# Three unused 32-byte tiles in a two-way cross-attention kernel: where the operands of three matmul stages begin

## The chip, the core and the metric

The kernel runs on one NeuronCore of one Trainium2 chip. The metric is the device time of one execution in microseconds (us). Before the change the median of three runs is 262.44 us (262.28 to 263.31).

## The reference

For each of 64 sequences, `x` is 128x256, `ctx` (a) and `fside` (v) are 128x128:

```
def _cma(x1, x2, ...):                     # once for a, once for v
    x1n = _ln(x1, ln1_g, ln1_b); x2n = _ln(x2, ln2_g, ln2_b)
    q = x1n @ Wq + bq; k = x2n @ Wk + bk; v = x2n @ Wv + bv
    attn = softmax(einsum('bqe,bke->bqk', q, k) * scale)
    return einsum('bqk,bke->bqe', attn, v) @ Wo + bo
output = _cma(x, ctx, ...) + _cma(x, fside, ...) + x
return _ln(output, ln_g, ln_b) @ fc_W + fc_b + output
```

## The kernel before

**What is folded.** Once, at the start, the weights are multiplied together: M = Wq' Wk'^T scaled (tiles `m_hi`, `m_lo`), O = Wv' Wo' (`o_hi`, `o_lo`) and F, the folded last matrix (`f_hi`, `f_lo`). So the scores of a sequence are (M applied to the turned, normalised x) against the turned, normalised context, and no q, k or v is made. A "hi" tile is a matrix rounded to fp32r by a copy, and "lo" is what the rounding left. A product of two such matrices is three fp32r matmuls: hi by hi, hi by lo, lo by hi.

**A period.** The 64 sequences are worked on in 32 pairs, and every engine runs a loop of periods. TensorE's program is one list in a fixed order. In a period in the middle of the run, TensorE does, each for the pair whose turn it is:

| stage | lines | stationary operand | moving operand | instructions |
|---|---|---|---|---|
| yT, turning of yn | L850 | yn | ident | 4 transposes |
| pT, turning of attn | L829 | attn | ident | 4 transposes |
| xT, turning of xn | L912 | xn | ident | 4 transposes |
| s, scores | L898 | uT | mixed (cT for the first two pairs) | 4 fp32 matmuls, 8 records |
| ac, attention by context | L938 | cn | attnT | 4 fp32 matmuls, 8 records |
| u, M by turned x | L953, L954, L958 | m_hi, m_lo | xT_hi, xT_lo | 12 fp32r matmuls of 256 columns |
| y, ac by O | L968, L969, L973 | acT_hi, acT_lo | o_hi, o_lo | 12 fp32r matmuls of 256 columns |
| f, turned y by F | L867, L868, L880 | yT_hi, yT_lo | f_hi, f_lo | 12 fp32r matmuls of 256 columns |

The stationary operand is the weight load (PEld, 128 columns); the moving one streams through. An fp32 matmul of 128 columns shows as two records in the trace, an fp32r matmul as one. ScalarE takes each finished bank out of PSUM (`xT_hi` L436, `attnT` L441, `acT_hi` L460, `yT_hi` L431, `uT` L473), normalises x and y (L453, L480) and takes the exponentials (L466). VectorE makes the low parts (`xT_lo` L731, `acT_lo` L614, `yT_lo` L609), the maxima, the statistics, and adds the residuals. GpSimd makes the scalars of the norms (L341 to L349), the normalised context (`cn`, L358) and `attn` (L366). SyncE's queue loads, stores, and sends the turned context through DRAM (`turned` to `mixed`).

**Where tiles lie.** `sb(name, shape, dtype)` allocates an SBUF tile. Tiles follow one another in the order of the declarations, each beginning at the next multiple of 32 bytes of the partition. Nothing is ever freed. The addresses in the program before, as bytes past a multiple of 64 (all are multiples of 32):

| tiles | before | after |
|---|---|---|
| ident, wq, wkv, wo, wf | 0 | 0 |
| f2, q2T, k2T, v2T | 32 | 32 |
| m_hi, m_lo, o_hi, o_lo, f_hi, f_lo | 32 | 0 |
| x_ring, raw, cn, turned, mixed, y, stats | 32 | 0 |
| var_eps, power, mean_rstd, rstd, offset | 0 | 32 |
| xn, xT_hi, xT_lo, cT, uT, neg_max | 0 | 0 |
| exps, exp_sum | 32 | 32 |
| inv_sum | 0 | 0 |
| attn, attnT | 32 | 32 |
| acT_hi, acT_lo, yn, yT_hi, yT_lo, result | 32 | 0 |

Slices of the operands of u, y and f begin at multiples of 512 or 1,024 bytes within their tiles, so each slice has its tile's remainder.

Of the kernel before, what the change touches and what calls it, by code (L numbers as in the profile page):

```python
# [37 lines left out]
P = 128  # L38
# [7 lines left out]
def xattn_kernel(nc, x, ctx_in, fside, w_q, w_kv, w_o, fc_w, vector_cols, bias_rows, out):  # L46
# [20 lines left out]
    with es:  # L67
        def sb(name, shape, dt=FP32):
            return es.enter_context(nc.sbuf_tensor(name, shape, dt))
# [36 lines left out]
        q2T = sb("q2T", [P, 2, KE, DT])  # L106
        k2T = sb("k2T", [P, 2, KE, P])
        v2T = sb("v2T", [P, 2, KE, P])
        m_hi = sb("m_hi", [P, 2, KT, P], F32R)
        m_lo = sb("m_lo", [P, 2, KT, P], F32R)  # L110
        o_hi = sb("o_hi", [P, 2, DT], F32R)
# [17 lines left out]
        mean_rstd = sb("mean_rstd", [P, 2, 8])  # L129
        rstd = sb("rstd", [P, RING, 8])  # L130
        offset = sb("offset", [P, RING, 8])
        xn = sb("xn", [P, 2, 2, DT])
        xT_hi = [sb(f"xT_hi{s}", [P, KT, 2 * P], F32R) for s in range(2)]
        xT_lo = [sb(f"xT_lo{s}", [P, KT, 2 * P], F32R) for s in range(2)]
# [5 lines left out]
        inv_sum = sb("inv_sum", [P, 2, 4])  # L140
        attn = sb("attn", [P, 2, 4, P])
        attnT = sb("attnT", [P, 2, 4, P])
        acT_hi = [sb(f"acT_hi{s}", [P, 4, P], F32R) for s in range(2)]
        acT_lo = [sb(f"acT_lo{s}", [P, 4, P], F32R) for s in range(2)]
        yn = sb("yn", [P, 2, 2, DT])
# [884 lines left out]
```

How the kernel before makes its waits and increments, by code:

```python
        def wait_pairs(eng, semaphore, count):  # L197
            if count > 0:
                eng.wait_ge(semaphore, count)
# [62 lines left out]
            def write_blocks(p):  # L263
                sp.wait_ge(turned_ready, p + 1 - TURNED_ON_PE)
                if p - 2 >= TURNED_ON_PE:
                    sp.wait_ge(mixed_in[p % 2], mixes(p - 2))
                sp.dma_start(scratch[p % 2], turned[:, p % 2].rearrange("p j m c -> p j (m c)")).then_inc(written, 16)
# [1 line left out]
            def read_blocks(p):  # L270
                sp.wait_ge(written, 16 * (p + 1 - TURNED_ON_PE))
                wait_pairs(sp, s_done, p - 1)
                for j in range(4):
                    sp.dma_start(mixed[32 * j:32 * j + 32, p % 2].rearrange("p i m c -> p i (m c)"),
                                 scratch[p % 2, :, j, :].rearrange("(i p) n -> p i n", i=4)).then_inc(mixed_in[p % 2], 16)
# [1 line left out]
            def store(p):  # L278
                w = p % 2
                if is_last(p):
                    for b, ready in enumerate((out_first_ready, out_ready)):
                        sp.wait_ge(ready, 1 if b == 0 else PAIRS)
                        sp.dma_start(out[2 * PAIRS - 2 + b], result[:, w, b, :]).then_inc(stored[w], 16)
                else:
                    sp.wait_ge(out_ready, p + 1)
                    sp.dma_start(out_pairs[p], result[:, w, :, :]).then_inc(stored[w], 16)
# [75 lines left out]
            def normalise_attn(t):  # L362
                w = t % 2
                pool.wait_ge(inv_ready, t + 1)
                wait_pairs(pool, pT_done, t - 1)
```

## Time and profile before

| | |
|---|---|
| median of three runs | 262.44 us |
| the profiled execution, its own time | 262.48 us |
| its span, first to last instruction | 260.7 us |
| TensorE busy (PE / weight loads PEld) | 250.8 / 245.0 us |
| VectorE (DVE) / ScalarE (ACT) / GpSimd (POOL) busy | 218.3 / 201.2 / 174.2 us |
| granted TensorE clock, mean | 1.000 |
| moved by DMA | 43.19 MB |

"Busy" is the union of an engine's records. Records of TensorE overlap, because a matmul's record runs on while the next streams, so a duration there is not a price. The price of one matmul in a run of them is the distance from its start to the start of the next. The timeline merges neighbouring records of one line, with the start of the first and the count.

### The profile page before, as it was taken

To read this page: it belongs to the slowest core of one execution; us is meant where nothing else is said; L and a number is where in the kernel's file an instruction comes from. 1 tells how busy PE (TensorE), PEld (TensorE's weight loads), DVE (VectorE), ACT (ScalarE), POOL (GpSimd) and SP (SyncE) were. 2 spreads that over 40 slices of the span, in tenths; PEclk is the share of its full clock that TensorE was granted. 3 is DMA by queue.
4 is the path that set the end of the run, shared out by engine and by line. 5 is a ranking of instruction groups with operands and counts; after the bars stand their busy time and mean duration, and the time that the engine had idled before them with its cause. 6 is when DMAs were issued, how large, how long until landed. Compare 5 with 4: busy or idle time off the path is not lost.

```text
span 260.7 us, 6739 instructions
## 1 busy us (share of the span) xinstructions
PE 250.8 (96%) x2134; PEld 245.0 (94%) x2134; DVE 218.3 (84%) x415; ACT 201.2 (77%) x566; POOL 174.2 (67%) x359
## 2 busy tenths in 40 slices
PE   7699879999999999999999999999999999999995
PEld 7577879999999999999999999999999999999884
DVE  3576987888888999888888899988888889776784
ACT  3576788888888888988888888898888888887741
POOL 1598997677667767767766776777876776633240
PEclk9999999999999999999999999999999999999999
DMA  6975464566655566566655565556665543332104
GB/s 176 325 197 175 113 171 118 147 202 205 189 176 173 170 173 176 167 197 202 203 178 180 164 186 167 181 166 201 205 201 177 170 151 113 121 116 90 44 1 160
DMA packets 58501, 43.19 MB, mean 166 GB/s; under 512 B 4705, under 2 KB 54625, under 8 KB 58466
## 3 DMA queue, kind: packets, MB, share of 16 engines
q1 hardware_dynamic: 58466, 42.77, 54.5%
q8 instruction: 17, 0.28, 0.4%
q14 instruction: 18, 0.15, 0.2%
HBM read 26.49 MB, written 16.25 MB: 164 GB/s over the span
## 4 chain that ended last, share of the span: by engine, by line
PE 83%; POOL 7%; DVE 4%; DMA 2%; issue 1%; ACT 1%; SPq 1%; DVEq 0%; POOLq 0%
PE bank_s L898 10%; PE bank_ac L938 10%; PE bank_u L953 5%; PE bank_y L973 5%; PE bank_y L968 5%; PE bank_y L969 5%; PE bank_u L954 5%; PE bank_u L958 5%; PE bank_pT L829 5%; PE bank_xT L912 5%; PE bank_f L880 5%; PE bank_f L868 5%; PE bank_f L867 5%; PE bank_ac L850 5%; POOL cn L358 3%; POOL power L343 2%
## 5 line engine op out<-in xcount | busy, mean ns | idle before, releaser
L358 POOL TENSOR_SCALAR cn<-raw,rstd,offset 128x128 f32<-128x128 f32 x128 | 56.4, 459 | 3.2
L343 POOL TENSOR_TENSOR power<-var_eps,minus_half 128x8 f32<-128x8 f32 (+2 forms) x37 | 54.3, 1468 | 2.9
L366 POOL TENSOR_TENSOR attn<-exps,inv_sum 128x512 f32<-128x512 f32 x31 | 32.3, 1043 | 35.5 <-DVE inv_sum L620 35.5
L466 ACT ACTIVATE exps<-bank_s,neg_max 128x128 f32<-128x128 f32 x128 | 45.1, 373 | 1.0 <-DVE neg_max L604 1.0
L431 ACT ACTIVATE yT_hi<-bank_ac 128x512 fp32r<-128x512 f32 x28 | 16.7, 597 | 31.1 <-PE bank_ac L850 31.1
L453 ACT ACTIVATE xn<-x_ring,offset,rstd 128x256 f32<-128x256 f32 x64 | 35.1, 606 | 3.2 <-POOL offset L349 3.2
L480 ACT ACTIVATE yn<-y,offset,rstd 128x256 f32<-128x256 f32 x63 | 35.1, 622 | 2.3 <-POOL offset L349 2.3
L953 PE MATMUL bank_u<-xT_hi,m_hi 128*128 128x256 f32 x128 | 35.9, 303 | 0.0
L938 PE MATMUL bank_ac<-attnT,cn 128*128 128x128 f32 x256 | 34.0, 276 | 0.4 <-ACT attnT L441 0.4
L954 PE MATMUL bank_u<-xT_hi,m_lo 128*128 128x256 f32 x128 | 33.2, 281 | 0.0
L731 DVE TENSOR_TENSOR xT_lo<-bank_xT,xT_hi 128x512 fp32r<-128x512 f32 x32 | 22.1, 691 | 12.7 <-ACT xT_hi L436 12.6
L968 PE MATMUL bank_y<-o_hi,acT_hi 128*128 128x256 f32 x126 | 32.3, 280 | 0.2 <-ACT acT_hi L460 0.2
L969 PE MATMUL bank_y<-o_lo,acT_hi 128*128 128x256 f32 x126 | 32.1, 278 | 0.0
L898 PE MATMUL bank_s<-mixed,uT 128*128 128x128 f32 x240 | 31.8, 275 | 0.0
L938 PEld LDWEIGHTS bank_ac<-attnT,cn 128*128 128x128 f32 x256 | 31.1, 192 | 0.6 <-ACT attnT L441 0.6
L867 PE MATMUL bank_f<-f_hi,yT_hi 128*128 128x256 f32 x120 | 30.4, 278 | 0.0
L868 PE MATMUL bank_f<-f_lo,yT_hi 128*128 128x256 f32 x120 | 30.2, 276 | 0.0
L898 PEld LDWEIGHTS bank_s<-mixed,uT 128*128 128x128 f32 x240 | 29.2, 192 | 0.0
L609 DVE TENSOR_TENSOR yT_lo<-bank_ac,yT_hi 128x512 fp32r<-128x512 f32 x28 | 19.4, 692 | 10.3 <-ACT yT_hi L431 10.3
L466 ACT ACTIVATION_READ_ACCUMULATOR exps<-bank_s,neg_max 128x1 f32 x128 | 27.2, 212 | 0.0
L637 DVE BATCH_NORM_STATS2 stats<-x_ring 128x6 f32<-128x512 f32 x32 | 22.6, 707 | 3.7 <-DMA raw<-in_fside 3.6
L341 POOL TENSOR_TENSOR var_eps<-stats,counts_eps 128x8 f32<-128x8 f32 (+2 forms) x36 | 7.3, 204 | 27.4 <-DVE stats L673 19.7
(154 smaller groups left out, 705.2 us busy)
## 6 DMA issues: line engine op xcount, KB each, us to landing
x_ring<-in_x SPq DMA_DIRECT2D x32, 256.0 KB, 2.8
out<-result SPq DMA_DIRECT2D x31, 256.0 KB, 3.3
scratch<-turned SPq DMA_DIRECT2D x30, 256.0 KB, 2.1
mixed<-scratch SPq DMA_DIRECT2D x120, 64.0 KB, 2.8
raw<-in_ctx SPq DMA_DIRECT2D x32, 128.0 KB, 2.8
raw<-in_fside SPq DMA_DIRECT2D x32, 128.0 KB, 3.2
wq<-in_Wq SPq DMA_DIRECT2D x2, 256.0 KB, 3.1
wkv<-in_Wkv SPq DMA_DIRECT2D x2, 256.0 KB, 5.1
```

What stands on the lines that cost most here:

```text
L343: pool.tensor_tensor(power[:, w, cols], var_eps[:, w, cols], minus_half[:, cols], ALU.pow).then_inc(power_done, 1)
L358: last = pool.tensor_scalar(cn[:, p % CN_RING, a, b, :], raw[:, r, a, b, :], rstd[:, r, i:i + 1], offset[:, r, i:i + 1], ALU.mult, ALU.add)
L453: last = act.activation(xn[:, w, b, :], x_ring[:, (t + 2) % X_RING, b, :], ACT.Identity, bias=offset[:, r, b:b + 1], scale=rstd[:, r, b:b ...
L466: last = act.activation(exps[:, w, i, :], bank_s[:, i * P:(i + 1) * P], ACT.Exp, bias=neg_max[:, w, i:i + 1], accum_out=exp_sum[:, w, i:i ...
L867: pe.matmul(o, yT_hi[slot][:, k, b, :], f_hi[:, k, :], start=(k == 0), stop=False)
L868: pe.matmul(o, yT_hi[slot][:, k, b, :], f_lo[:, k, :], start=False, stop=False)
L898: last = pe.matmul(bank_s[:, at:at + P], uT[:, slot, a, b, :], cT_ab, start=True, stop=True)
L938: last = pe.matmul(bank_ac[:, i * P:(i + 1) * P], cn[:, (t - 1) % CN_RING, i // 2, i % 2, :], attnT[:, v, i, :], start=True, stop=True)
L953: pe.matmul(u, m_hi[:, a, k, :], xT_hi[v][:, k, :], start=(k == 0), stop=False)
L954: pe.matmul(u, m_lo[:, a, k, :], xT_hi[v][:, k, :], start=False, stop=False)
L968: pe.matmul(o, acT_hi[v][:, 2 * a + b, :], o_hi[:, a, :], start=(a == 0), stop=False)
L969: pe.matmul(o, acT_hi[v][:, 2 * a + b, :], o_lo[:, a, :], start=False, stop=False)
```

## The change

Three tiles that nothing reads or writes are declared, each of 8 fp32 values per partition, which is 32 bytes. No instruction, wait, loop or size of another tile is changed. What changes is the address of all that is declared after each of them: by 32 bytes from `m_hi` on, by 64 bytes from `xn` on, and by 96 bytes from `acT_hi0` on.

```
         v2T = sb("v2T", [P, 2, KE, P])
+        sb("space0", [P, 8])
         m_hi = sb("m_hi", [P, 2, KT, P], F32R)
...
         offset = sb("offset", [P, RING, 8])
+        sb("space1", [P, 8])
         xn = sb("xn", [P, 2, 2, DT])
...
         attnT = sb("attnT", [P, 2, 4, P])
+        sb("space2", [P, 8])
         acT_hi = [sb(f"acT_hi{s}", [P, 4, P], F32R) for s in range(2)]
```

## Rows read from the trace of the kernel before

**Rows 1.** The page, busy time by engine, and granted clock by slice.

```profile
PE 250.8 (96%) x2134; PEld 245.0 (94%) x2134; DVE 218.3 (84%) x415; ACT 201.2 (77%) x566; POOL 174.2 (67%) x359
PEclk9999999999999999999999999999999999999999
```

**Rows 2.** Windows: stretch, length, busy us (records) of each engine, clock, DMA.

```profile
120.00:180.00 60.00, 60.00 (x532) 60.00 (x531) 54.16 (x100) 49.85 (x141) 43.54 (x85) 1.00 0.61 185
246.00:261.00 15.00, 11.34 (x89) 10.28 (x88) 9.44 (x19) 5.20 (x10) 2.96 (x10) 1.00 0.21 71
```

**Rows 3.** Waits from 45 to 235 us: total, times, longest.

```profile
ACT yT_hi L431 <- PE bank_ac L850: 29.6, 26, 1.1
DVE yT_lo L609 <- ACT yT_hi L431: 9.7, 26, 0.4
DVE xT_lo L731 <- ACT xT_hi L436: 7.4, 26, 0.3
```

**Rows 4.** Timeline of TensorE, first u matmul of two periods, far apart.

```profile
41.48 0.36 PE L953 MATMUL bank_u<-xT_hi,m_hi 128*128 128x256 f32 x1
...
237.49 0.36 PE L953 MATMUL bank_u<-xT_hi,m_hi 128*128 128x256 f32 x1
```

**Rows 5.** Timeline of TensorE in one period: start, duration, line.

```profile
134.14 1.06 PE L898 MATMUL bank_s<-mixed,uT 128*128 128x128 f32 x8
135.03 1.06 PE L938 MATMUL bank_ac<-attnT,cn 128*128 128x128 f32 x8
135.85 0.36 PE L953 MATMUL bank_u<-xT_hi,m_hi 128*128 128x256 f32 x1
136.05 0.28 PE L954 MATMUL bank_u<-xT_hi,m_lo 128*128 128x256 f32 x1
...
137.35 0.28 PE L968 MATMUL bank_y<-o_hi,acT_hi 128*128 128x256 f32 x1
...
137.82 0.39 PE L973 MATMUL bank_y<-o_hi,acT_lo 128*128 128x256 f32 x2
...
138.73 0.28 PE L867 MATMUL bank_f<-f_hi,yT_hi 128*128 128x256 f32 x1
...
140.09 0.60 PE L850 MATMUL bank_ac<-ident,yn 128*128 128x128 f32 x4
140.53 0.60 PE L829 MATMUL bank_pT<-ident,attn 128*128 128x128 f32 x4
140.96 0.60 PE L912 MATMUL bank_xT<-ident,xn 128*128 128x128 f32 x4
141.40 0.28 PE L898 MATMUL bank_s<-mixed,uT 128*128 128x128 f32 x1
```

**Rows 6.** Timeline of TensorE at the start: scores with cT, then u.

```profile
18.37 1.06 PE L898 MATMUL bank_s<-cT,uT 128*128 128x128 f32 x8
19.18 0.37 PE L953 MATMUL bank_u<-xT_hi,m_hi 128*128 128x256 f32 x1
```

**Rows 7.** Timeline of TensorE near the end: f matmuls with no u ahead.

```profile
252.29 0.37 PE L867 MATMUL bank_ac<-f_hi,yT_hi 128*128 128x256 f32 x1
252.50 0.28 PE L868 MATMUL bank_ac<-f_lo,yT_hi 128*128 128x256 f32 x1
...
252.85 0.39 PE L880 MATMUL bank_ac<-f_hi,yT_lo 128*128 128x256 f32 x2
...
253.76 0.28 PE L867 MATMUL bank_f<-f_hi,yT_hi 128*128 128x256 f32 x1
```

**Rows 8.** Timeline of VectorE and GpSimd in the period of Rows 5.

```profile
136.91 0.67 DVE L614 TENSOR_TENSOR acT_lo<-bank_ac,acT_hi 128x512 fp32r<-128x512 f32 x1
...
139.01 1.04 POOL L366 TENSOR_TENSOR attn<-exps,inv_sum 128x512 f32<-128x512 f32 x1 [1.12 <-DVE inv_sum L620]
```

**Rows 9.** Groups by line and shape: busy us, mean ns; idle before.

```profile
L453 ACT ACTIVATE xn<-x_ring,offset,rstd 128x256 f32<-128x256 f32 x64 | 35.1, 606 | 3.2 <-POOL offset L349 3.2
L480 ACT ACTIVATE yn<-y,offset,rstd 128x256 f32<-128x256 f32 x63 | 35.1, 622 | 2.3 <-POOL offset L349 2.3
```

More of the change, by code:

```diff
@@ L108, in xattn_kernel @@
         v2T = sb("v2T", [P, 2, KE, P])
+        sb("space0", [P, 8])
         m_hi = sb("m_hi", [P, 2, KT, P], F32R)
@@ L131, in xattn_kernel @@
         offset = sb("offset", [P, RING, 8])
+        sb("space1", [P, 8])
         xn = sb("xn", [P, 2, 2, DT])
@@ L142, in xattn_kernel @@
         attnT = sb("attnT", [P, 2, 4, P])
+        sb("space2", [P, 8])
         acT_hi = [sb(f"acT_hi{s}", [P, 4, P], F32R) for s in range(2)]
```

## The prediction

> **What bounds the kernel now.** I read the page first: TensorE is busy 250.8 of a span of 260.7 us, and its granted clock is at the upper level (2.4 GHz) in every slice [rows 1], so no stall or clock change hides a price. The windows say where it is bound: from 120 to 180 us TensorE is busy 60.00 of 60.00 us, VectorE 54.16; only the start and the last 15 us (11.34 busy) have gaps [rows 2]. The waits of the middle show nobody waited for by TensorE. The others wait for it, directly or through ScalarE: ScalarE's yT_hi 29.6 us over 26 periods, or 1.1 each; VectorE's two low parts 9.7 and 7.4 us, together 0.66 us a period [rows 3]. So in the middle a period lasts as long as TensorE needs for its list, and whatever the list saves or loses is passed on. The first u of two periods stands at 41.48 and 237.49 us [rows 4]: 196.01 us apart, at 7.26 us from one to the next (the s of one period at 134.14, of the next at 141.40) [rows 5], which is 27 periods, so 28 u bursts lie in this bound stretch.
>
> **What a matmul costs there.** Starts, not durations [rows 5]:
> - transposes: 140.09 to 141.40 for 12, 109.2 ns each; 0.44, 0.43 and 0.44 us for the fours of yn (32 past a multiple of 64), attn (32) and xn (0).
> - s: 134.14 to 135.03 for 8 records, 111 ns (to the nanosecond a run of 112, 112, 111, so 111.7).
> - u: from its second matmul, 136.05, to y's first, 137.35: 11 distances in 1.30 us, 118 ns.
> - y: its first four distances, 137.35 to 137.82, are 0.47 us, still 118 ns; then 137.82 to 138.73 for 8, 114 ns.
> - f: 138.73 to 140.09 for 12, 113.3 ns.
> The first u matmul (135.85 to 136.05, 0.20 us) is the passage from fp32 to fp32r matmuls.
>
 What u has of its own beside its addresses is that its weights alternate between hi and lo, where y and f load each hi tile twice; but f's passages to its lo weights load new ones as well, and cost nothing extra.
>
> **The change part by part.** No instruction is added, moved or removed, no wait, no DMA and no queue's order; there is no program time to add. Only addresses move.
>
> 1. fp32 matmuls and transposes. mixed and cn go to 0, attnT stays at 32, xn stays at 0. Four s matmuls with both operands at 0 took 18.37 to 19.18, 0.81 us up to the start of u [rows 6]; four ac matmuls with both at 32 took 135.03 to 135.85, 0.82 us up to the start of u [rows 5]. The transposes don't tell 0 from 32 either. These parts are worth 0.
>
> 2. u, y, f: 36 fp32r matmuls a period. 35 of the distances after their starts can move: 15 dear ones (11 of u, y's first four) at 1.77 us together, and 20 (137.82 to 140.09) at 2.27 us, in all 4.04 us. No row shows an fp32r matmul with both operands at 0, so the new price is bounded: from below by the transposes' 109.2 ns, from above by u's 118 ns. I take 111.7 ns, that of the nearest row: s with cT, both operands at 0, whose weights are, like these, 128 four-byte columns that are no transpose. Then 35 x 0.1117 = 3.91 us, 0.13 us less a period; times 28 = 3.7 us. At 109.2 it is 3.82 us, 0.22 less, 6.1 us in all. At 113.3 with only the dear 15 mended it is 1.70 against 1.77. At 118 the 20 cost 2.36 against 2.27.
>
> The row of the transposes shows 109.2 ns for 256 column times. The Trainium skill (TensorE: Matmul & The Clock Gate, "Wait — 56ns, not 53.3ns?") gives columns by 2.4 GHz plus about 2.5 ns back to back, which is an estimate of 109.2 ns for 256 columns; the trace agrees for transposes and not for fp32r. By it the sum would be the lower bound, 6.1 us.
>
> 3. Start and end. Four u bursts at the start and some 80 fp32r matmuls at the end lie partly beside waits. At 2 ns for each of the 80 it is 0.16 us; I count 0.1.
>
> 4. The other engines. x_ring, raw, cn, y, yn, result go to 0, rstd and offset to 32. ScalarE's xn (from 32 to 0) takes 606 ns and its yn (32 to 32) 622 [rows 9]: 16 ns at most, on an engine that waits 1.1 us a period [rows 3]. If all 6.5 us of VectorE's work in a period (54.16 / 60 x 7.26) [rows 2] became a sixteenth longer, 0.4 us, it would fit into its 0.66 us of waiting. So 0, hidden behind TensorE's list. Of transfers the same: none ends a wait in the middle [rows 3].
>
> What is late next when the list gets shorter: acT_lo ends at 137.58, 0.24 us before the matmul at 137.82 that needs it, and attn ends at 140.05, 0.48 us before 140.53 [rows 5, 8]. acT_lo starts out from the end of ac, so what it can lose is the gain of u and y's first four only: 15 x (118 - 111.7), 0.10 us, at worst 0.14. attn is counted from xT's end and sees the whole period's 0.13 to 0.22. Both covers hold.
>
> **Sum.** 3.7 + 0.1 = 3.8 us. The profiled execution took 262.48 us, 1.8 outside its span of 260.7, and is 0.04 from the median of 262.44. 262.44 - 3.8 = 258.6 us.
>
> **The rivals.**
>
> A. Only the relative position counts: u is dear because its operands lie differently (0 and 32) and y and f are at their best already (32 and 32). For it: near the end two f bursts with no u ahead settle to 113 by themselves, 0.91 us for 8 from 252.85 on, after a passage of three at 117 [rows 7], while u never settles in 11. Against: nothing. The 15 dear ones go to 113.3 (1.70 us), or keep such a passage (1.71): 0.06 to 0.07 us by 28 is 1.7 to 2.0 us. 260.6 us.
>
> B. It doesn't do what it says: the start modulo 64 is not what makes u dear, but another property of its addresses or its alternating weights. For it: fp32 matmuls and transposes don't see the 32 bytes at all [rows 5, 6]. 262.4 us, and within 0.5% of it. On the page that the rule is from, the Trainium skill (SBUF — State Buffer, "Door 1: The DMA port swizzle") says that SBUF lines have 16 bytes; by that a start at 32 or 64 is the same, and nothing changes. No run here shows lines of 16 bytes.
>
> C. The other side, slower: it is a moving operand at 0 that costs, since the only stage that has one is the dearest. u stays at 118, and y and f join it: the 20 at 113.5 go to 118. It decides for slower as soon as y and f's distances pass those of before with u unchanged. 0.09 us by 28 is 2.6, with the end 2.8 us: 265.2 us. Against: that transposes, with ident at 0, are the cheapest.
>
> **Chances.** Forecast (u, y and f all below 113): 0.45, with its own range from 256.0 (6.1 us and 0.3 for the end at 109.2) to 259.5 (all at 112.5: 3.94 us, 2.8 less and 0.1). A 0.22. B 0.16. C 0.17. The range over the cases reaches from the lower bound, 255.9, over A and B with B's scatter to 262.9, and leaves out C. 0.5% is 1.3 us, about what a measurement of this kernel can tell from no change. Faster: 0.45 and nearly all of A, 0.66. Same: B and the rest of A, 0.18. Slower: 0.16.
>
> **What would show it.** In a period of the middle: f's 12 distances in 1.34 us, not 1.36, u's 11 in 1.23, not 1.30; the period 7.13 us; s, ac and the transposes unchanged at 0.89, 0.82 and 1.31 us; no new wait of TensorE. A: f at 1.36 and the period at 7.19 to 7.20. B: all as before. C: f at 1.42, the period at 7.35. The forecast is wrong if f's distance stays at 113.3 or if something other than TensorE starts to end its waits.

## The result, and the profile after

The changed kernel takes 265.19 us (median of six runs, 265.0 to 266.65), the kernel before 262.36 us beside it: a ratio of 1.0109, 95% interval 1.0084 to 1.0134. It is slower, by a little over 1% and clear of the scatter. The forecast was 258.6 us, faster. Rival C said 265.2 us; its number came out and its mechanism did not, as the experiments show. One of the ten executions of first_tile_alone below was slow (362.04 us at a mean granted clock of 0.66) and stays out of its ratio.

The page of the changed kernel: busy time, and granted clock by slice (answers to [rows 1]).

```profile
PE 255.5 (96%) x2134; PEld 250.6 (95%) x2134; DVE 219.5 (83%) x415; ACT 201.2 (76%) x566; POOL 174.3 (66%) x359
PEclk9799999999999999999999999999999999999999
```

TensorE is 4.7 us busier with the same 2,134 matmuls; ScalarE (201.2 us) and GpSimd (174.3) are as before. Windows of the changed kernel (answers to [rows 2]; the columns after the stretch are busy us of PE, PEld, DVE, ACT, POOL, then the granted clock):

```profile
0.00:20.00 20.00, 16.41 (x99) 15.33 (x100) 10.35 (x36) 10.75 (x28) 10.27 (x35) 0.91 0.77 229
120.00:180.00 60.00, 60.00 (x524) 60.00 (x523) 53.99 (x99) 48.13 (x137) 42.48 (x81) 1.00 0.62 181
```

In the middle TensorE still fills 60.00 of 60.00 us, with 524 matmuls where it had 532. The first row explains why the profiled execution (266.65 us, span 264.8) is above the median: its clock was at the lower level (1.2 GHz) for part of the first 20 us (0.91 on the mean), and its fifth u stands 1.19 us later than before's, at 42.67 against 41.48 us. The five other runs have a mean clock of 1.00. Timeline of TensorE, the first u of the same two periods as in [rows 4]:

```profile
42.67 0.36 PE L956 MATMUL bank_u<-xT_hi,m_hi 128*128 128x256 f32 x1
...
241.56 0.36 PE L956 MATMUL bank_u<-xT_hi,m_hi 128*128 128x256 f32 x1
```

They lie 198.89 us apart instead of 196.01: 27 periods of 7.367 us instead of 7.259 (to the nanosecond 198.897 and 196.005 us). That is the whole loss: 2.88 us by the rows shown, and the medians differ by 2.83. One period of it (answers to [rows 5]):

```profile
136.29 0.60 PE L915 MATMUL bank_xT<-ident,xn 128*128 128x128 f32 x4
136.73 1.06 PE L901 MATMUL bank_s<-mixed,uT 128*128 128x128 f32 x8
137.62 1.06 PE L941 MATMUL bank_ac<-attnT,cn 128*128 128x128 f32 x8
138.43 0.36 PE L956 MATMUL bank_u<-xT_hi,m_hi 128*128 128x256 f32 x1
138.63 0.28 PE L957 MATMUL bank_u<-xT_hi,m_lo 128*128 128x256 f32 x1
...
139.94 0.28 PE L971 MATMUL bank_y<-o_hi,acT_hi 128*128 128x256 f32 x1
...
141.36 0.28 PE L870 MATMUL bank_f<-f_hi,yT_hi 128*128 128x256 f32 x1
...
142.78 0.38 PE L853 MATMUL bank_ac<-ident,yn 128*128 128x128 f32 x2
```

Starts again, not durations: s 0.89 and ac 0.81 us as before; u's 11 distances 1.31 us, 119 ns (118 before); y's twelve 1.42 us, 118 ns, where it had 1.38 and 115; f's twelve 1.42 us, 119 ns, where it had 1.36 and 113.3. So y and f lose 0.10 us a period between them and u under 0.01. No stage got cheaper. The durations of single records (0.28) say nothing of it.

ScalarE's two normalisations, the pair of [rows 9]. yn moved from 32 to 0 past a multiple of 64 and takes 623 ns against 622:

```profile
L456 ACT ACTIVATE xn<-x_ring,offset,rstd 128x256 f32<-128x256 f32 x64 | 35.1, 606 | 2.7 <-POOL offset L352 2.7
L483 ACT ACTIVATE yn<-y,offset,rstd 128x256 f32<-128x256 f32 x63 | 35.1, 623 | 2.2 <-POOL offset L352 2.2
```

### The profile page after: what moved, and what is told of

It reads as the page before. It is cut to its first block, busy times and chain, and to the rows that moved or that the text cites. A ratio compares the mean times of both kernels' runs of the same rounds, so it can differ in the third digit from the quotient of the medians.

```text
span 264.8 us, 6739 instructions
## 1 busy us (share of the span) xinstructions
PE 255.5 (96%) x2134; PEld 250.6 (95%) x2134; DVE 219.5 (83%) x415; ACT 201.2 (76%) x566; POOL 174.3 (66%) x359
## 4 chain that ended last, share of the span: by engine, by line
PE 88%; POOL 3%; DVE 3%; DMA 2%; ACT 1%; SPq 1%; issue 1%; DVEq 0%; POOLq 0%
PE bank_s L901 10%; PE bank_ac L941 10%; PE bank_y L976 5%; PE bank_u L956 5%; PE bank_u L961 5%; PE bank_y L971 5%; PE bank_u L957 5%; PE bank_y L972 5%; PE bank_f L870 5%; PE bank_f L871 5%; PE bank_xT L915 5%; PE bank_f L883 5%; PE bank_pT L832 5%; PE bank_ac L853 4%; DMA wkv<-in_Wkv 2%; POOL cn L361 1%
## 5 line engine op out<-in xcount | busy, mean ns | idle before, releaser
L870 PE MATMUL bank_f<-f_hi,yT_hi 128*128 128x256 f32 x120 | 31.5, 283 | 0.0
L871 PE MATMUL bank_f<-f_lo,yT_hi 128*128 128x256 f32 x120 | 31.2, 282 | 0.0
L961 PE MATMUL bank_u<-xT_lo,m_hi 128*128 128x256 f32 x128 | 25.7, 283 | 0.0
```

The costliest lines, as they stand in the source:

```text
L870: pe.matmul(o, yT_hi[slot][:, k, b, :], f_hi[:, k, :], start=(k == 0), stop=False)
L871: pe.matmul(o, yT_hi[slot][:, k, b, :], f_lo[:, k, :], start=False, stop=False)
L961: last = pe.matmul(u, m_hi[:, a, k, :], xT_lo[v][:, k, :], start=False, stop=(k == KT - 1))
```

## The experiments

In all of them only addresses move, by unused tiles of a multiple of 32 bytes (`space`, with the bytes beside it), unless it is said. A "burst" is the 12 matmuls of u, y or f in one period, a "remainder" what an address leaves when divided by 64 or 128. "Distance" is from here on the address of a stage's weights less that of its moving operand (a time from start to start is given in us or ns). All slices and all hi and lo tiles of a stage lie multiples of 512 bytes apart, so the distance modulo 512 is one number for a stage. In the kernel before it is 288 in u (32 modulo 128) and 320 in y and f (64 modulo 128); in the changed one 256 in u and 384 in y and f (all 0 modulo 128). Periods below are the mean of 27, from the fifth to the last u burst; ratios are to the kernel before beside them (medians of 262.07 to 262.42 us). A period is read from the one trace of a kernel, a median from all its executions, and the time up to the fifth u differs between the traces, from 40.70 to 42.67 us. So a median and 27 periods agree only to about 1 us.

### Four single moves

**x_at_32.**

```
+        sb("space0", [P, 8])           # 32 bytes
         xT_hi = [...]
         xT_lo = [...]
+        sb("space1", [P, 8])           # 32 bytes
         cT = sb("cT", ...)
```

> The kernel before with xT_hi and xT_lo alone moved, from 0 to 32 past a multiple of 64, so that u too has both operands at 32. Theory M (a moving operand that begins at 0 costs, at 32 it does not): u's 11 distances fall from 118 to about 113.3 ns after the passage, the period from 7.26 to 7.19 us, the time from 262.4 to 260.4 us. Theory U (u is dear for a reason of its own, such as weights that alternate between hi and lo): nothing moves, 262.4 us.

265.03 us, ratio 1.0111 (1.0093 to 1.0129), period 7.367 us. Timeline of TensorE, with the first record of each stage:

```profile
108.05 0.37 PE L955 MATMUL bank_u<-xT_hi,m_hi 128*128 128x256 f32 x1
...
109.56 0.28 PE L970 MATMUL bank_y<-o_hi,acT_hi 128*128 128x256 f32 x1
...
110.98 0.28 PE L869 MATMUL bank_f<-f_hi,yT_hi 128*128 128x256 f32 x1
...
112.40 0.60 PE L852 MATMUL bank_ac<-ident,yn 128*128 128x128 f32 x4
```

u didn't get cheaper (1.51 us from its start to y's), and y and f, which were not meant to be touched and still have both operands at 32 modulo 64, take 1.42 us each. What did change for them is that acT and yT moved by 64 bytes with the two tiles ahead. M falls, and a modulus of 64 with it. U's forecast of no change fails too, but its idea, that u is dear for its alternating weights, does not fall here, since u stayed dear. It falls below, in the runs where u reaches 113.3 ns with the same weights in the same order.

**w_at_0, of_at_0, m_at_0_x_at_32.** The tile ahead of `acT_hi` alone; 32 bytes ahead of `o_hi` and of `x_ring`; 32 bytes ahead of `m_hi`, `o_hi`, `xT_hi` and `cT`.

> The kernel before with the third tile of the change alone: acT, yT, yn and result go to 0, so y and f have weights at 0 and moving operands at 32. Theory M: y and f stay at 113.3 ns, period 7.26 us, 262.4 us. Theory W (it is the weights at 0 that cost): y and f go to 118 to 119 ns, period 7.36 us, 265.2 us. Theory B (both at 0 are needed for the cost): 262.4 us, as M.

> The kernel before with o_hi, o_lo, f_hi, f_lo alone moved to 0, so y and f have moving operands at 0 and weights still at 32, as u has. Theory M: y and f go to 118 to 119 ns, period 7.36 us, 265.2 us. Theories W and B: unchanged, 113.3 ns and 262.4 us.

> The kernel before with both operands of u exchanged: m_hi and m_lo at 0, xT_hi and xT_lo at 32. Theory M: as x_at_32, u at 113.3 ns, period 7.19 us, 260.4 us. Theory R (operands must lie alike): u stays at 118, 262.4 us, while x_at_32 gets its 260.4. Theory U: 262.4 us.

Modulo 64 these move what their expectations name and nothing else. Modulo 128 they move more: in the second u's distance goes from 32 to 96, in the third that of y and f from 64 to 0.

All slower: 265.30 us (1.0124, 1.0109 to 1.0139), 264.26 us (1.0089, 1.0072 to 1.0106) and 264.77 us (1.0112, 1.0080 to 1.0144), with periods of 7.368, 7.320 and 7.347 us. W and M each "explain" one of the first two, and neither explains both. Sorted by distance modulo 128 the stages of all six kernels fall in line: at 0 (y and f here in the third, and in x_at_32 and the changed kernel) 118.4 ns, at 96 (y and f in the first two) 117.1 to 119.1, at 96 in u 116.9, at 32 in u 118.4 to 118.7, and at 64 113.4 (f before, and y before once it has settled; y's first four are at 118 ns there).

### Is it the distance, or where each operand lies?

**first_tile_alone.** The change's first tile and nothing else.

> The kernel before with the first of the three tiles alone: everything from m_hi on moves by 32 bytes, so every operand of u, y and f changes its remainder by 32, and no distance between the weights and the moving operand of a stage changes. Theory S (what counts is the distance between the two operands modulo 128: 64 is good, 0, 32 and 96 are not): y and f stay at 113.4 ns, u at 118, period 7.26 us, 262.2 us. Theory M (the start of the moving operand, 0 costs) and every theory of single remainders: y and f, now with the moving operand at 64 modulo 128, go to 118, u to 113, period about 7.30 us, 263.2 us.

262.17 us (262.10 without the slow execution), ratio 1.0004 (0.9990 to 1.0019), period 7.260 us:

```profile
106.38 0.36 PE L954 MATMUL bank_u<-xT_hi,m_hi 128*128 128x256 f32 x1
...
107.89 0.28 PE L969 MATMUL bank_y<-o_hi,acT_hi 128*128 128x256 f32 x1
...
109.26 0.28 PE L868 MATMUL bank_f<-f_hi,yT_hi 128*128 128x256 f32 x1
...
110.63 0.60 PE L851 MATMUL bank_ac<-ident,yn 128*128 128x128 f32 x4
```

Every remainder changed, no distance did, and y and f are at 1.37 us each, where they had 1.38 and 1.36. The weights of y and f lie at 0 modulo 128 here and in w_at_0, their moving operand at 64 here and in of_at_0, and those two are dear. So no remainder of one operand sorts the runs, and distances are left.

**after_with_64_more.** The changed kernel, with a third tile three times as long.

```
-        sb("space2", [P, 8])
+        sb("space2", [P, 24])          # 96 bytes instead of 32
```

> The changed kernel with the third tile 96 bytes long instead of 32. Every operand of u, y and f still begins at a multiple of 64, but in y and f the weights now lie 448 bytes past the moving operand modulo 512, 64 modulo 128, where the changed kernel has 384, 0 modulo 128. Theory D (the distance modulo 128 decides whether the 113.3 ns pace is possible; only 64 allows it): y and f back to 113.4 ns, period 7.26 us or a mixture of it with 7.36, 262.2 to 263.7 us. Theory M (a start at a multiple of 64 costs): y and f stay at 118.5, 265.2 us.

262.09 us, ratio 0.9988 (0.9970 to 1.0005), period 7.247 us:

```profile
106.20 0.36 PE L956 MATMUL bank_u<-xT_hi,m_hi 128*128 128x256 f32 x1
...
107.71 0.28 PE L971 MATMUL bank_y<-o_hi,acT_hi 128*128 128x256 f32 x1
...
109.07 0.28 PE L870 MATMUL bank_f<-f_hi,yT_hi 128*128 128x256 f32 x1
...
110.44 0.60 PE L853 MATMUL bank_ac<-ident,yn 128*128 128x128 f32 x4
```

Every operand is at a multiple of 64 as in the changed kernel, and the loss is gone: y 1.36 and f 1.37 us.

**acT_moved_64.** The kernel before with 64 bytes ahead of `acT_hi`.

> The kernel before with acT, yT and what lies behind them moved by 64 bytes. No operand changes its remainder modulo 64, the distance in y and f goes from 320 to 384, 0 modulo 128. Theory D: y and f at 118.5 ns in the repeating pattern 120, 119, 115, 118, 122 of the changed kernel, period 7.36 us, 265.1 us. Every theory of remainders modulo 64: 262.2 us.

265.89 us, ratio 1.0126 (1.0103 to 1.0149), period 7.399 us:

```profile
107.68 0.36 PE L954 MATMUL bank_u<-xT_hi,m_hi 128*128 128x256 f32 x1
...
109.18 0.28 PE L969 MATMUL bank_y<-o_hi,acT_hi 128*128 128x256 f32 x1
...
110.62 0.28 PE L868 MATMUL bank_f<-f_hi,yT_hi 128*128 128x256 f32 x1
...
112.07 0.60 PE L851 MATMUL bank_ac<-ident,yn 128*128 128x128 f32 x4
```

No remainder modulo 64 changed, and it is the slowest of the kernels with an unchanged list: y 1.44, f 1.45 us (120, 122 and 118 ns in turn, not the pattern that I named). With the run above it is the pair that settles the cause: 64 bytes ahead of acT take the changed kernel's loss away, and the same 64 bytes bring it into the kernel before.

**sixteen_off.** `acT` and `yT` as one tile each, cut so that the distance is 80 in y and 48 in f, modulo 128.

```
+        acT = sb("acT", [P, 2056], F32R)
+        acT_hi = [acT[:, 4 + 512 * s:516 + 512 * s].rearrange("p (i n) -> p i n", i=4) for s in range(2)]
...
+        yT = sb("yT", [P, 2168], F32R)
...
```

> The kernel before with the weights of y 16 bytes further (distance 80 modulo 128) and those of f 16 bytes nearer (48 modulo 128). If the good distance is a point at 64, y and f go to 117 to 119 ns, period about 7.36 us, 265 us; if it is a stretch around 64, both stay at 113.4 and the time at 262.2 us.

264.82 us in its one run, period 7.360 us:

```profile
108.79 0.28 PE L970 MATMUL bank_y<-o_hi,acT 128*128 128x256 f32 x1
...
110.21 0.28 PE L869 MATMUL bank_f<-f_hi,yT 128*128 128x256 f32 x1
...
111.63 0.60 PE L852 MATMUL bank_ac<-ident,yn 128*128 128x128 f32 x4
```

y and f take 1.42 us each, 118.5 ns a matmul. Sixteen bytes to either side lose all of it.

### Two gaits at the good distance

If 64 modulo 128 is good, u should have it too. Four kernels give it one of the four such distances: 96 bytes ahead of `xT_hi` and 416 ahead of `cT` (u at 192), 480 and 32 (320), 352 and 160 (448), and one with 224 ahead of `xT_hi`, 416 ahead of `acT_hi` and 256 ahead of `yT_hi` (64 in u, 448 in y, 192 in f).

> The kernel before with xT alone moved, by 96 bytes (what lies behind by 512), so that u's weights lie 192 bytes past its moving operand modulo 512, which is 64 modulo 128; y and f keep their 320, also 64 modulo 128. Theory S: u falls from 118 to 113.3 ns, y's first four too, period 7.26 to 7.19 us, 262.2 to 260.2 us. Theory P (320 modulo 512, or 64 modulo 256, is meant, not 64 modulo 128): unchanged, 262.2 us. Theory U (u is dear for its alternating weights): unchanged.

> The kernel before with xT alone moved by 480 bytes, so that u has exactly the distance of y and f, 320 modulo 512, with the same remainders. Theories S and P: period 7.19 us, 260.2 us. Theory U: unchanged at 7.26 us, 262.2 us.

> The kernel before with xT alone moved by 352 bytes: the distance of u is 448, the last of the four that are 64 modulo 128; y and f stay at 320. Theory D with two gaits (at 64 a burst runs either at 113.3 or at 117.7 ns, by the state in which it is entered, and passes its gait on): periods between 7.18 us (all three good) and 7.33 us (all three bad), possibly in turn; the total between 260.2 and 263.7 us. Theory D without gaits: 260.2 us.

> The kernel before with xT, acT and yT moved so that the weights lie 64 (u), 448 (y) and 192 (f) bytes past the moving operand modulo 512, all 64 modulo 128. Theory S: u, y and f all at 113.3 to 113.5 ns, period 7.19 us, 260.2 us. Theory P: u, y and f at 117 to 119 ns, period 7.36 us, 265 us. A stage that differs from the others tells which of the four distances is bad.

| kernel | median us | ratio (interval) | period us | y bursts in turn, us |
|---|---|---|---|---|
| x_moved_96 | 262.84 | 1.0018 (1.0000 to 1.0035) | 7.295 | 1.41, 1.375 |
| x_moved_480 | 263.65 | 1.0057 (1.0037 to 1.0078) | 7.315 | 1.41, 1.41, 1.41, 1.37 |
| x_moved_352 | 262.17 | 0.9996 (0.9972 to 1.0019) | 7.295 | 1.41, 1.375 |
| apart_64_448_192 | 262.14 | 1.0007 (0.9992 to 1.0021) | 7.251 | 1.42, 1.36, 1.36 |

None got the 260.2 us of theory S. (The median of x_moved_352 is no proof against its longer period: its fifth u stands at 40.70 us, 0.78 earlier than before's.) In three of them y and f kept their distance modulo 512 and are dearer in some periods, cheap in others, in a strict rhythm. Two neighbouring periods of x_moved_480:

```profile
121.59 0.37 PE L955 MATMUL bank_u<-xT_hi,m_hi 128*128 128x256 f32 x1
...
123.08 0.28 PE L970 MATMUL bank_y<-o_hi,acT_hi 128*128 128x256 f32 x1
...
124.49 0.28 PE L869 MATMUL bank_f<-f_hi,yT_hi 128*128 128x256 f32 x1
...
125.90 0.60 PE L852 MATMUL bank_ac<-ident,yn 128*128 128x128 f32 x4
...
128.92 0.36 PE L955 MATMUL bank_u<-xT_hi,m_hi 128*128 128x256 f32 x1
...
130.41 0.28 PE L970 MATMUL bank_y<-o_hi,acT_hi 128*128 128x256 f32 x1
...
131.79 0.28 PE L869 MATMUL bank_f<-f_hi,yT_hi 128*128 128x256 f32 x1
...
133.15 0.60 PE L852 MATMUL bank_ac<-ident,yn 128*128 128x128 f32 x4
```

The same instructions at the same distances: f takes 1.41 us (117.7 ns) and then 1.36 us (113.3 ns). Neighbouring periods do use different buffers (`yT_hi0`, then `yT_hi1`), a multiple of 512 bytes apart. That alone could make a rhythm of two, as in x_moved_96 and x_moved_352, but not one of four or three: there the same buffer is cheap in one of its turns and dear in another. So at 64 modulo 128 there are two prices for the same addresses; I call them gaits. f had the gait of the y ahead of it in every period of these kernels; y did not always have that of u (all_apart_aligned, below). At the other distances no burst in the middle of any run has reached 113.3; the lowest is 116.6 ns, in u at 96.

**x_480_one_more, after_one_more, after_64_one_more.** x_moved_480, the changed kernel and after_with_64_more, with one transpose a period issued twice:

```
-                for i in range(4):
+                for i in (0, 1, 2, 3, 3):
                     last = pe.transpose(bank_pT[:, i * P:(i + 1) * P], attn[:, slot, i, :], ident[:, :])
```

> The kernel x_moved_480 (every distance 64 modulo 128; u good in one period of four, y and f in one of four) with the fourth transpose of attn issued twice in each period: no address changes, each burst is entered 109 ns later. Theory G (at 64 the gait is chosen by the moment at which a burst is entered): the share or the rhythm of the good bursts changes from one in four; period 7.33 + 0.11 = 7.44 us on average if not, between 7.29 and 7.44 if it does. Theory A (addresses alone choose the gait): still one in four, 7.44 us.

> The changed kernel with the fourth transpose of attn issued twice in each period. Theory D (at distance 0 modulo 128 the good pace is never reached, whatever the moment of entry): u, y and f stay at 118 to 119.2 ns, period 7.37 + 0.11 = 7.48 us, about 268.2 us. If the 64 only mattered by shifting the moment of entry, some bursts would now run at 113.3.

> The kernel after_with_64_more with the fourth transpose of attn issued twice in each period. Theory D with gaits: y and f at 113.3 if u, at distance 0, still hands over well, period 7.25 + 0.11 = 7.36 us, 265 us; if the moment of entry matters here too, some y and f bursts run at 117.7.

One execution of each. x_480_one_more: 268.53 us, period 7.434, 0.119 more than x_moved_480. u now is cheap in every other period (1.465 and 1.50 us in turn, starts of u and y below), where it dipped in one of four, and y and f never are (1.41 to 1.42 us in all periods).

```profile
116.55 0.36 PE L955 MATMUL bank_u<-xT_hi,m_hi 128*128 128x256 f32 x1
...
118.05 0.28 PE L970 MATMUL bank_y<-o_hi,acT_hi 128*128 128x256 f32 x1
...
124.00 0.37 PE L955 MATMUL bank_u<-xT_hi,m_hi 128*128 128x256 f32 x1
...
125.46 0.28 PE L970 MATMUL bank_y<-o_hi,acT_hi 128*128 128x256 f32 x1
```

No address changed, and the four executions of x_moved_480 lie within 0.16 us of each other, so addresses alone don't choose the gait. after_one_more: 269.52 us, period 7.473 (7.367 and 0.106 for the transpose), no burst at 113.3. after_64_one_more: 266.53 us, period 7.366, y 1.36 and f 1.365 us in every period. So the effect of the distance stands when the moment of entry is moved, on both sides. The last two totals are 1.3 and 1.5 us above the expected ones though the periods are as expected: behind the start of the last u 24.6 and 24.2 us pass, where the changed kernel and after_with_64_more have 23.3 and 23.2.

**all_apart_aligned.** after_with_64_more with xT 64 bytes further (64 ahead of `xT_hi`, 32 instead of 96 ahead of `acT_hi`).

> The kernel after_with_64_more with xT moved by another 64 bytes: every operand at a multiple of 64 and every distance 64 modulo 128 (192 in u, 448 in y and f). Theory D with gaits: periods of 7.18 (all good) to 7.33 us (all bad), perhaps in turn; 260.0 to 263.7 us. It is also the candidate for a kernel faster than both: if u reaches 113.3 in every period, 260.2 us.

264.29 us, ratio 1.0081 (1.0064 to 1.0098), period 7.319 us. The total is above the range that I gave. Two periods:

```profile
114.36 0.36 PE L957 MATMUL bank_u<-xT_hi,m_hi 128*128 128x256 f32 x1
...
115.81 0.28 PE L972 MATMUL bank_y<-o_hi,acT_hi 128*128 128x256 f32 x1
...
117.22 0.28 PE L871 MATMUL bank_f<-f_hi,yT_hi 128*128 128x256 f32 x1
...
118.64 0.60 PE L854 MATMUL bank_ac<-ident,yn 128*128 128x128 f32 x4
...
121.65 0.36 PE L957 MATMUL bank_u<-xT_hi,m_hi 128*128 128x256 f32 x1
...
123.15 0.28 PE L972 MATMUL bank_y<-o_hi,acT_hi 128*128 128x256 f32 x1
```

u reaches 113.3 in every other period, 1.451 us, the cheapest u of all runs (1.498 in the others); y and f are in the 117.7 gait throughout (1.414 and 1.417 us). Against after_with_64_more u gains 0.035 us a period on the mean, and y and f lose 0.107 together.

This is also what the ten kernels with y and f at 64 show side by side. In the four where u is at 0 or 32 (before, first_tile_alone, after_with_64_more, after_64_one_more) y and f are cheap in every period, but for a passage at y's start in the first two. In the six where u is at 64 too, y and f are dear in some periods or in all. Why is not shown.

## Why the prediction was wrong

- **What bounds the kernel: right.** TensorE's list set the period before and after, the cost per period times 27 is the loss, and the two covers of acT_lo and attn were not needed, since the list got longer.
- **Prices from starts, 28 bursts, 7.26 us, start and end about unchanged: right.**
- **fp32 matmuls and transposes worth 0: right,** 0.89, 0.81 and 0.44 us a four as before.
- **The failed step is part 2, the price of an fp32r matmul with both operands at 0 modulo 64.** I took 111.7 ns from s with cT. It measures 119 in u and 118.4 in y and f. The 35 times from start to start were to add up to 3.91 us instead of 4.04, and add up to 4.15 (138.63 to 142.78): a term of 3.7 us to be gained was 2.9 us to be lost. The row that I called nearest was an fp32 matmul, and I had just shown that fp32 matmuls don't see addresses at all; such a row can't price what addresses do to fp32r. The upper bound of 118 ns, from u, was the near one.
- **The estimate behind it, 17 stretches of 64 bytes against 16: wrong.** In after_with_64_more the moving operand starts at a multiple of 64, so no row touches a 17th stretch, and y and f are still at 113.3. That 113.3 is 17/16 of 106.7 stays unexplained. The "256 column times" of a transpose are an estimate as well: its rows show 128 columns and 109.2 ns.
- **Sorting u against y and f by remainders modulo 64: too coarse.** The rows had two prices and two sets of addresses. Modulo 64, the sets differed in one number; modulo 128 they differ in all three, weights, moving operand and distance. Had I written the addresses down modulo 128 and higher, I would have seen that the change takes y and f's distance from 320 to 384.
- **Rival A** named the right kind of thing, the relative position, with a wrong best case (alike). The change made the operands alike, and that is among the bad distances. Its remark that u never settles while y and f do is the trace of the effect.
- **Rival B** had the right words and the wrong time. That the start modulo 64 is not what makes u dear, but another property of its addresses, is what first_tile_alone and acT_moved_64 show; its other guess, the alternating weights, fell. From it I took that nothing changes, 262.4 us, without asking whether the change moves that other property. In y and f it does.
- **Rival C** gave 265.2 us for a chance of 0.17. Its mechanism, a moving operand at 0 costs, is refuted by x_at_32 and acT_moved_64 (at 32, and dear) and after_with_64_more (at 0, and cheap). Its number was luck: it took its price, 118 ns, from the one row of a dear fp32r matmul, and the time followed. (0.09 us by 28 is 2.5 and not 2.6, so it should have read 265.1 us; and 0.13 by 28 is 3.6, not 3.7.)
- **The other engines at 0: right.** yn 623 against 622 ns; no new wait in the middle.

## What to carry to other kernels

Where TensorE is bound by fp32r matmuls, take the time from start to start, and list the addresses of each stage's weights and moving operand with their difference modulo 128, before touching alignment: a harmless tile declared between the two operands of a stage changes their distance, and here such tiles cost 1.1%. A tile ahead of both changed nothing. Then measure, since 64 modulo 128 in every stage was slower (264.29 us) than 64 in two of the three (262.09 us). An unknown price belongs to the nearest row that shows the effect at all, not to the row whose shape is nearest. When two kernels differ by addresses, make the pair that changes every remainder and no distance, and the one that does the reverse.

## What the runs showed of the hardware

- fp32r matmuls of 128 weights and 256 columns went at 113.3 ns only where the distance between their operands is 64 modulo 128, and at 116.6 to 120.2 ns on the mean at 0, 32, 48, 80 and 96, in 18 traces. The dear distances show repeating patterns, such as 118, 122, 120, 119, 115 ns at 0 in the changed kernel; the distance modulo 128 doesn't fix the pattern, since acT_moved_64, at 0 too, has 120, 122, 118. fp32 matmuls (111.7) and transposes (109.2) kept one price in all kernels.
- At 64 there is a second gait of 117.7 ns. One more transpose a period changes which bursts take which (x_moved_480 against x_480_one_more), and f always took that of the y before it; rhythms of one, two, three and four periods repeat.
- The best fp32r price in any run is 113.3 ns. By the rule of the Trainium skill (TensorE: Matmul & The Clock Gate, "Wait — 56ns, not 53.3ns?"), columns by 2.4 GHz and about 2.5 ns, 256 columns would take an estimated 109.2 ns. No fp32r matmul of these runs shows that; the only rows at 109.2 are the transposes.
- The Trainium skill (TensorE: Matmul & The Clock Gate, "Step-by-step: what each phase is for") gives TensorE two independent SBUF read ports, one for the streaming operand and one for the weights. The runs show that the place of one fp32r operand relative to the other is worth 3 to 6% of a matmul (116.6 to 120.2 ns against 113.3), while the place of either alone is not. That suggests that the two reads meet somewhere; where was not tried, and no run shows ports.
- Open: why 64, and what chooses the gait. With the cheapest bursts seen (u 1.451, y 1.360, f 1.361 us) and the other stages as before a period would be 7.19 us and the kernel near 260.4 us, which is an estimate; no layout tried held that.
